# Keys and queries of the first attention projected once and laid out by DMAs, null keys in side-by-side halves, and a new order of the engines' work

## The diff under test

The queries and the keys are each projected once, by one product of 128 columns of weights; ScalarE copies the high half and VectorE subtracts for the low half, both into `hl`. Twelve DMAs for the keys and twelve for the queries, issued by SyncE, each carry 32 rows of 512 f16 numbers from `hl` to their places in `ka4` and `qa4`. GpSimd's masking now waits until all twelve of the keys have landed, and the first peaks also wait for those of the queries. For the null keys, high and low halves stand side by side in `nkx`: the high half of a query meets both in one product of 8 columns, its low half meets the high one in a second product, and VectorE adds the two sums where it copied one before. All five strings of `WEAVE` and the lags of four engines are replaced; the setup of the weights shrinks accordingly.

```diff
--- before.py
+++ after.py
@@ WEAVE (PE's of the five strings) @@
     "PE": (
-        "FPFPFPFFZZZPFPFFFPPFPFFFFPFFFFZZFFFPFPFZFPPZFFFFFPFPFZFPPPFZFPPZFPFZFFZFFPPPPZFPFFFFPZFFPPFZFPZF"
-        "FFPFZZSSFZZFFFZSSFFZFSSFZSSFZFSSZFVZSSFFZSSFVZSSFFZFFSSZFSSZFFFVFZZSSFFFVFZZSSFFVFSSFVZFSSVSSZFF"
-        "FFZVSSFFFVSSFFFVZSSZVSSZZFFFFFVSSFFFFVZZFFPPPPVFFZZFVFFPPVFFFPPFZPFZPFZFFZPFPPFFPFFPFFPFFPPFPFZZ"
-        "ZZZFPPPFFZZZPFFF"),
+        "FZFSSZFFSSZVFZFSSFZFSSZFFZSSFZSSVZFSSVFSSVZZSSFFFFVSSFFFVSSZZVSSVFFFVSSVZSSVZSSZFFFFFVSSFFFFZZSS"
+        "VFFFFFFFZZPPPPVZZVFZZPPVPPZFFZPPZFPPFPZPPFPFFFPPFFFFFFPZZZZZFFPFFFFPPFPFFFPFZZZFPFPFFPFPFFPPFFZZ"
+        "ZPFFFPFFFPFZZFFPFFPFPFFZFFFFFPFFPZFPZFPFPZFPFPFFZFFPZFFFFFZFFFPPPPFFFZFFFFFPPFFFZFFPPFZFPPFZFFSS"
+        "ZZFFZZSSFZFSSZFF"),
...
 LAG = {
-    "SP": {"F": 10, "P": 108, "Z": 116, "S": 80, "V": 32},
+    "SP": {"F": 262, "P": 108, "Z": 232, "S": 80, "V": 32},
     "POOL": {"F": 125, "P": 108, "Z": 116, "S": 80, "V": 32},
-    "PE": {"F": 96, "P": 85, "Z": 120, "S": 81, "V": 32},
-    "ACT": {"F": 94, "P": 84, "Z": 120, "S": 80, "V": 32},
-    "DVE": {"F": 113, "P": 98, "Z": 127, "S": 80, "V": 32},
+    "PE": {"F": 24, "P": 54, "Z": 98, "S": 75, "V": 32},
+    "ACT": {"F": 9, "P": 54, "Z": 87, "S": 58, "V": 32},
+    "DVE": {"F": 62, "P": 68, "Z": 112, "S": 80, "V": 32},
 }
...
-        wa4 = scratch[:, 2048:3072].rearrange("p (k g c) -> p k g c", k=2, g=GR)
+        wa2 = scratch[:, 2048:2048 + 2 * D].rearrange("p (k c) -> p k c", k=2)
         wa_sb = scratch[:, 3072:3072 + 3 * D]
         wfn = scratch[:, 3456:3456 + 3 * D].rearrange("p (k d) -> p k d", k=3)
         dist_i = bias_space[:, 0:S].bitcast(I32)
@@ -196,7 +196,7 @@
 
         ka4 = half(front_space, 0, 2 * S)
         qa4 = half(front_space, 2 * S, 4 * S)
-        ht = half(front_space, 4 * S, 5 * S)
+        hl = half(front_space, 4 * S, 6 * S)
...
-        wa4h = sb("wa4h", [P, 2, GR, P], F16)
-        wa4l = sb("wa4l", [P, 2, GR, P], F16)
+        wa2h = sb("wa2h", [P, 2, D], F16)
+        wa2l = sb("wa2l", [P, 2, D], F16)
...
-        nkh = sb("nkh", [P, NN * H], F16)
-        nkl = sb("nkl", [P, NN * H], F16)
+        nkx = sb("nkx", [P, 2, NN * H], F16)
+        nkh, nkl = nkx[:, 0, :], nkx[:, 1, :]
...
+        STACKS = 16 * GR * REPS
+
+        EACH = {a_proj: 2, a_hi: 2, a_lo: 2, a_stacked: STACKS, a_qstack: STACKS, a_masked: 4, a_keys: 13, xh_ready: 1, xl_ready: 1, xg_ready: 1, va_proj: 1,
                 va_ready: 1, vg_proj: 1, vg_ready: 1, a_filled: len(SLOTS_A), a_peak: len(UNITS_A), a_gpeak: T - 2, a_lift: T,
...
-                done(v.memset(wa4[:], 0.0))
                 for kind, sc in ((0, -WS), (1, WS)):
-                    w = wa_sb[:, kind * D:(kind + 1) * D].rearrange("p (g h d) -> p g h d", g=GR, d=DA)
-                    stack = wa4[:, kind, :, 0:ROWS].rearrange("p g (h r d) -> p g h r d", h=GR, r=REPS)
-                    for g in range(GR):
-                        for r in range(REPS):
-                            ins = v.tensor_scalar(stack[:, g, :, r, :], w[:, g, :, :], sc, None, ALU.mult)
+                    ins = v.tensor_scalar(wa2[:, kind, :], wa_sb[:, kind * D:(kind + 1) * D], sc, None, ALU.mult)
                 done(ins)
-                wv = wa4[:].rearrange("p k g c -> p (k g c)")
-                whv = wa4h[:].rearrange("p k g c -> p (k g c)")
-                wlv = wa4l[:].rearrange("p k g c -> p (k g c)")
-                done(v.tensor_copy(whv, wv))
-                done(v.tensor_tensor(wlv, wv, whv, ALU.subtract))
+                done(v.tensor_copy(wa2h[:], wa2))
+                done(v.tensor_tensor(wa2l[:], wa2, wa2h[:], ALU.subtract))
 
...
+                    def stack(dst, parts, stacked):
+
+                        for r, part in enumerate(parts):
+                            for g in range(GR):
+                                sp.dma_start(dst[r * 32:(r + 1) * 32, g, :], hl[g * 32:(g + 1) * 32, part, :]).then_inc(stacked, 16)
+
                     def front(n):
+                        if n == 8:
+                            sp.wait_ge(a_lo, at(a_lo, 1))
+                            stack(ka4, (0, 0, 1), a_stacked)
+                        if n == 9:
+                            sp.wait_ge(a_lo, at(a_lo, 2))
+                            stack(qa4, (2, 3, 2), a_qstack)
...
-                            pool.wait_ge(a_stacked, at(a_stacked, g + 1))
+                            pool.wait_ge(a_stacked, at(a_stacked, STACKS))
                             for kt in range(3):
...
                         if u == 0:
                             pe.wait_ge(va_ready, at(va_ready, 1))
+                            pe.wait_ge(a_qstack, at(a_qstack, STACKS))
                         if i < 3:
                             pe.wait_ge(a_keys, at(a_keys, 3 * ((h0 + nh - 1) // GR + 1)))
...
                             ins = pe.matmul(SA[:].rearrange("p (h c k) -> p c h k", h=nh, k=P)[:, c, :, :],
-                                            qa4[:, h0 // GR, i * P:(i + 1) * P], km[:, kt % 3, h0:h0 + nh, :],
+                                            qa4[0:ROWS, h0 // GR, i * P:(i + 1) * P], km[0:ROWS, kt % 3, h0:h0 + nh, :],
                                             start=False, stop=True, skip_group_check=True)
...
-                        if 6 <= n < 14:
+                        if 6 <= n < 8:
                             a = n - 6
-                            kind, grp = 1 - a // 4, a % 4
                             pe.wait_ge(xl_ready, at(xl_ready, 1))
-                            if a > 1:
-                                pe.wait_ge(a_stacked, at(a_stacked, a - 1))
-                            product(PROJ_A[a % 2][:], wa4h[:, kind, grp, :], wa4l[:, kind, grp, :], xh_a[:], xl_a[:]
-                                    ).then_inc(a_proj, 1)
+                            product(PROJ_A[a][:], wa2h[:, 1 - a, :], wa2l[:, 1 - a, :], xh_a[:], xl_a[:]).then_inc(a_proj, 1)
...
                     def b_nulls(hf):
                         pe.wait_ge(b_nlo, at(b_nlo, 8 * hf + 8))
                         for i in range(T):
-                            o = Z0[:, i * NN * HH:(i + 1) * NN * HH].rearrange("p (n h) -> p n h", n=NN)
+                            oo = Z0[:, 0:2 * T * NN * HH].rearrange("p (x n i h) -> p i x n h", x=2, i=T, n=NN)[:, i]
+                            o = oo[:, 0]
+                            kk = nkx[:].rearrange("p x (n h) -> p x n h", n=NN)
                             for b in range(4 * hf, 4 * hf + 4):
                                 s = slice(i * P, (i + 1) * P)
-                                oo = o[:, :, 2 * b - HH * hf:2 * b - HH * hf + 2]
-                                kk, kl_ = [x[:].rearrange("p (n h) -> p n h", n=NN)[:, :, 2 * b:2 * b + 2] for x in (nkh, nkl)]
-                                ins = product(oo, kqh[:, Q, b, s], kql[:, Q, b, s], kk, kl_, first=(i == 0 and b == 4 * hf))
+                                at_, of = slice(2 * b - HH * hf, 2 * b - HH * hf + 2), slice(2 * b, 2 * b + 2)
+                                pe.matmul(oo[:, :, :, at_], kqh[:, Q, b, s], kk[:, :, :, of],
+                                          start=(i == 0 and b == 4 * hf), stop=False, skip_group_check=True)
+                                pe.matmul(o[:, :, at_], kql[:, Q, b, s], kk[:, 0, :, of], start=False, stop=False, skip_group_check=True)
                             ins = pe.matmul(o, aug_p[0:DB, hf, :], aug_n[0:DB, :, :], start=False, stop=True, skip_group_check=True)
                         return ins
...
-                        if 6 <= n < 14:
+                        if 6 <= n < 8:
                             a = n - 6
                             act.wait_ge(a_proj, at(a_proj, a + 1))
-                            if a > 1:
-                                act.wait_ge(a_stacked, at(a_stacked, a - 1))
-                            copy(ht[:, a % 2, :], PROJ_A[a % 2][:]).then_inc(a_hi, 1)
+                            copy(hl[:, 2 * a, :], PROJ_A[a][:]).then_inc(a_hi, 1)
...
-                        if 7 <= n < 15:
+                        if 7 <= n < 9:
                             a = n - 7
-                            kind, grp = 1 - a // 4, a % 4
                             v.wait_ge(a_hi, at(a_hi, a + 1))
-                            dst = ka4 if kind else qa4
-                            v.scalar_tensor_tensor(out=dst[:, grp, :], in0=ht[:, a % 2, :], scalar=lo_rows[:, 2 * kind:2 * kind + 1],
-                                                   in1=PROJ_A[a % 2][:], op0=ALU.mult, op1=ALU.add).then_inc(a_stacked, 1)
+                            v.tensor_tensor(hl[:, 2 * a + 1, :], PROJ_A[a][:], hl[:, 2 * a, :], ALU.subtract).then_inc(a_lo, 1)
...
                     def b_null_of(z):
                         hf = z[1]
                         v.wait_ge(b_filled, at(b_filled, SLOTS_B.index(z) + 1))
-                        v.tensor_copy(tops[:, hf, :, :, 0:NN], Z0[:, 0:T * NN * HH].rearrange("p (i n h) -> p i h n", i=T, n=NN)
```

(50 more changed lines are left out.)

## The program it belongs to

```python
def reference(x, ...):                       # x: (16, 512, 128) f32, one sequence at a time in the kernel
    x = x + attn_a(layernorm(x), Wqkv, Wproj)
    x = x + ffn(layernorm(x), W_r, W_k, W_v, mu_r, mu_k)
    x = x + attn_b(layernorm(x), norm_g, norm_b, Wq, Wkv, q_scale, k_scale, null_kv, Wout)
    x = x + ffn(layernorm(x), W_r, W_k, W_v, mu_r, mu_k)
    return x

def attn_a(x, Wqkv, Wproj):                  # 16 heads of 8
    qkv = (x @ Wqkv).reshape(b, s, 3, 16, 8)
    q, k, v = qkv[:, :, 0], qkv[:, :, 1], qkv[:, :, 2]
    att = einsum('bshd,bthd->bhst', q, k) / sqrt(8)
    # allowed: causal and within 128 rows, or causal and col % 64 == 0
    att = softmax(where(allowed, att, -inf))
    return einsum('bhst,bthd->bshd', att, v).reshape(b, s, d) @ Wproj

def attn_b(x, ...):                          # 16 heads of 64, 2 null keys and values for each head
    xn = layernorm(x) * norm_g + norm_b
    q = (xn @ Wq) in heads; k, v = split(x @ Wkv) in heads
    k, v = concat(null keys, k), concat(null values, v)
    q, k = l2norm(q) * q_scale, l2norm(k) * k_scale
    sim = einsum('bhid,bhjd->bhij', q, k) * 8 + slopes * -|j - i|     # causal
    return softmax(sim) @ v in rows of 1024 @ Wout

def ffn(x, W_r, W_k, W_v, mu_r, mu_k):       # mixes each row with the row before it
    return sigmoid(xr @ W_r.T) * (square(relu(xk @ W_k.T)) @ W_v.T)
```

## Where the time went without the edit

| what | before |
|---|---|
| median of 3 executions | 2691.6 us (2685.29 to 2691.62) |
| profiled execution, its own time / its span | 2687.76 us / 2686.0 us |
| TensorE busy (PE) | 2507.0 us, 93% |
| VectorE busy (DVE) | 1964.2 us, 73% |
| ScalarE busy (ACT) | 1754.1 us, 65% |
| GpSimd busy (POOL) | 1471.4 us, 55% |
| mean granted TensorE clock | 0.971 of full speed |
| DMA | 16.42 MB, mean 6 GB/s |

### One profiled run, no edit

How to read it: one execution, slowest core, us unless ns; L and a number is a source line. 1 busy time by engine, 2 the same in 40 slices (tenths; PEclk the granted TensorE clock), 3 DMA queues, 4 the chain that set the end, 5 groups by cost and what they waited for, 6 DMA issues and landing times.

```text
span 2686.0 us, 84556 instructions
## 1 busy us (share of the span) xinstructions
PE 2507.0 (93%) x34932; PEld 1626.1 (61%) x34932; DVE 1964.2 (73%) x4280; ACT 1754.1 (65%) x2775; POOL 1471.4 (55%) x2448
## 2 busy tenths in 40 slices
PE   2769999999999999999999999999999999999977
PEld 0335757657575765757566575756657575665746
DVE  6358595977869587695958769596886959688572
ACT  1246757667675766768577676867767686776755
POOL 3024737556473755647375663746566374656455
PEclk9779999999999999999999999999999999999988
DMA  1000000000000000000000000000000000000000
GB/s 43 1 5 2 7 5 6 6 2 6 6 7 5 7 6 2 6 6 7 5 6 2 6 6 6 7 5 7 2 6 6 6 7 5 6 2 6 2 5 6
DMA packets 20567, 16.42 MB, mean 6 GB/s; under 512 B 1856, under 2 KB 19936, under 8 KB 20064
## 3 DMA queue, kind: packets, MB, share of 16 engines
q1 hardware_dynamic: 20192, 11.02, 1.4%
HBM read 6.82 MB, written 4.19 MB: 4 GB/s over the span
## 4 chain that ended last, share of the span: by engine, by line
PE 70%; DVE 14%; POOL 10%; ACT 3%; issue 2%; DVEq 0%
PE scores_b L1192 11%; POOL km L853 8%; PE out_a L1001 5%; PE scores_a L979 4%; PE peaks_a L943 4%; PE scores_a L982 3%; PE peaks_b L1258 3%; PE scores_b L542 3%; PE peaks_a L947 3%; PE peaks_b L1153 3%; PE scores_b L544 2%; PE scores_b L543 2%; DVE scratch L1619 2%; PE out_b L1224 2%; DVE tops L1638 2%
## 5 line engine op out<-in xcount | busy, mean ns | idle before, releaser
L899 POOL TENSOR_TENSOR pl<-scratch,ph 128x256 f16<-128x256 f32 x1280 | 818.6, 671 | 286.6 <-ACT ph L537 285.9
L853 POOL TENSOR_TENSOR km<-front_space,head_rows 96x256 f16<-96x256 f16 x512 | 302.5, 622 | 503.8 <-PE scores_a L982 378.4
L887 POOL TENSOR_TENSOR kql<-scratch,kqh 128x256 f16<-128x256 f32 x512 | 333.0, 684 | 394.2 <-ACT kqh L537 394.2
L1416 ACT ACTIVATE scratch<-scores_b 128x1024 f32<-128x1024 f32 x320 | 326.7, 1021 | 118.4 <-PE scores_b L1202 99.5
L1638 DVE TENSOR_REDUCE tops<-peaks_b 128x2 f32<-128x1024 f32 (+2 forms) x384 | 320.9, 864 | 77.5 <-PE peaks_b L1162 74.2
L1339 ACT ACTIVATE front_space<-scores_a 128x512 f32<-128x512 f32 x448 | 265.2, 592 | 162.9 <-PE scores_a L982 161.5
L1483 DVE TENSOR_REDUCE amin<-peaks_a 128x2 f32<-128x512 f32 (+1 forms) x448 | 307.0, 685 | 63.5 <-PE peaks_a L947 62.1
L537 ACT ACTIVATE ph<-scratch 128x1024 f16<-128x1024 f32 x320 | 338.0, 1056 | 17.2 <-PE out_b L1226 13.8
L1224 PE MATMUL out_b<-vbh,ph 128*128 128x65 f16 x2560 | 285.7, 194 | 0.0
L1226 PE MATMUL out_b<-vbh,pl 128*128 128x65 f16 x2560 | 285.1, 194 | 0.0
L1225 PE MATMUL out_b<-vbl,ph 128*128 128x64 f16 x2560 | 284.7, 193 | 0.0
(11 more groups left out here) (319 smaller groups left out, 6707.4 us busy)
## 6 DMA issues: line engine op xcount, KB each, us to landing
x_in<-in_L_attn_a_x SPq DMA_DIRECT2D x16, 256.0 KB, 2.9
out<-x_b SPq DMA_DIRECT2D x16, 256.0 KB, 2.3
kqh<-in_L_attn_b_Wkv SPq DMA_DIRECT2D x1, 1024.0 KB, 4.8
scratch<-in_L_attn_b_Wq SPq DMA_DIRECT2D x1, 512.0 KB
wout<-in_L_attn_b_Wout SPq DMA_DIRECT2D x1, 512.0 KB
scratch<-in_L_attn_a_Wqkv SPq DMA_DIRECT2D x1, 192.0 KB
nv_sb<-in_L_attn_b_null_kv SPq DMA_DIRECT2D x12, 4.0 KB
wproj<-in_L_attn_a_Wproj SPq DMA_DIRECT2D x1, 64.0 KB
```

Source lines behind the costliest of these rows:

```text
L853: ins = nc.gpsimd.tensor_tensor(km[0:ROWS, kt % 3, g * GR + j:g * GR + j + 2, :], ka4[0:ROWS, g, kt * P:(kt + 1) * P].unsqueeze(1).broadca ...
L887: ins = nc.gpsimd.tensor_tensor(kql[:, a % 8 // 4, pair_of(a), s], raw[:, a % 8, s], kqh[:, a % 8 // 4, pair_of(a), s], ALU.subtract)
L899: ins = nc.gpsimd.tensor_tensor(pl[:, f % RING, s], pf[:, f % 3, s], ph[:, f % RING, s], ALU.subtract)
L1416: act.activation(pf[:, f % 3, :], Z1[:], ACT.Exp).then_inc(b_exp, 1)
```

## Timing with the edit

The kernel now needs 5.8% more time.

| | before | after |
|---|---|---|
| median of 4 executions | 2689.6 us (2685.3 to 2691.6) | 2843.9 us (2842.0 to 2846.7) |
| ratio to before | 1 | 1.0577, 95% interval 1.0559 to 1.0595 |
| span of the profiled execution | 2686.0 us | 2844.9 us |
| TensorE busy | 2507.0 us, 93% | 2504.8 us, 88% |
| mean granted clock | 0.971 | 0.938 |

A forecast was written before the change was run, and what follows sets the result against it. TensorE was taken to bound the steady part; 63 us from the front and 13 us from the nulls, 76 us together, came off 2691.6 us to give 2615 us, range 2580 to 2685 us.

The forecast's parts named there:

- TensorE sets the time, and removed matmuls come off in full: Steady part: TensorE is busy 164.4 of 168 us, so work taken from it comes off the end almost in full.
- 18 products of 512 columns: Front: eight projections of three products become two, 18 products less per sequence, starts 0.22 us apart, saving 63 us.
- the nulls: Null keys: two products instead of three, starts 0.03 us apart, saving 13 to 15 us if eight columns cost like four.
- 24 DMAs priced as one landing: Ahead of the masking: 24 DMAs of 32 KB per sequence add one landing of about 2.9 us, off TensorE.
- bad case: TensorE waits each sequence for landing and first group's six masks, 6.6 us, 106 us in all: 2721 us; slower given 0.16.
- It stays hidden if the new order leaves other work between: Between projection and peaks: the tight DMA and masking chain costs nothing if other streams' work remains there.
- main uncertainty: Order of steps replaced on all engines, which also sets how the pipeline fills and drains; no separate size given.
- TensorE's rows at 0.98: Steady part: TensorE's granted clock of 0.98, read in a stretch of 168 us before the change.

## Afterwards

### Why the prediction was wrong

The main cause of the outcome: two new stalls of TensorE in each sequence, each with a stretch at half clock behind it. One is the wait for 24 DMAs that a single queue issues one after another, the other a VectorE instruction that the new order sets against a long run of GpSimd. With the 24 DMAs made six with the same bytes in all and the GpSimd run cut by one wait the kernel takes 2668.5 us, with the six DMAs alone 2746.9 us, with the run alone cut 2762.5 us, and with neither 2843.9 us, against 2689.6 us before. The six DMAs leave out that each group of heads gets its own rows; they show what the row of DMAs costs and are not a repair.

- **TensorE sets the time, and removed matmuls come off in full: right.** The forecast took 63 us for 18 products of 512 columns and 13 us for the nulls, 76 us in all, 4.75 us for each sequence. TensorE's work at full clock fell from 151.7 to 147.0 us for a sequence, 4.7 us, a figure good to about half a microsecond. The pair of null products of 8 and 4 columns starts 0.03 us apart, as two of 4 columns did, so the doubled width cost nothing that shows.

- **24 DMAs priced as one landing: the step that failed first.** The forecast took the 2.9 us of a 256 KB load as the price of laying out keys and queries, and even its bad case took one landing and six masks, 6.6 us. A landing was shorter than that, 1.9 us. But the issues do not overlap: 24 at a median of 0.59 us, a few of them longer, made a row of 16.3 us, and TensorE went on 17.6 us after the first issue. The row is set by the number of DMAs and not by their bytes: six DMAs with the same bytes in all, at 0.60 us each, cut the idle time ahead of the first peaks from 101 to 38 us and the whole time by 97 us. The bad case named this place rightly and set the price wrongly: it charged TensorE 6.6 us for each sequence, 2721 us in all; TensorE stood there for about 3.5 us, and yet the time was 2843.9 us, by the half clock behind this stall and by a second stall that the forecast did not have. The Trainium skill, "DMA: Bandwidth & Descriptors", section "Issuing engines are not separate DMA queues", says that the issuing engine's time to start a DMA is usually small relative to the DMA itself; here 0.59 us stands beside a landing of 1.9 us, and 24 in a row made the issue the larger part.

- **"It stays hidden if the new order leaves other work between": the condition did not hold.** TensorE had work of other streams for most of the row of DMAs, and then stood for 3.5 us, since the first peaks wait for keys and queries alike. With the old order on the four computing engines it was worse, 2872.8 us: there GpSimd stood for the keys in its fixed order, 9.5 us in one sequence, with the low halves of the exponentials of another sequence behind them, and TensorE waited 159 us in all for those. So the new order is not the cause by itself; it suits these DMAs a little better than the old one. The old operations in the new order were not run.

- **The new order was named as the main uncertainty, but not how it would bite.** It moved the scaling of the row minima into a run of 20 GpSimd instructions without a gap. The instruction needs 0.17 us where GpSimd is idle; here it stood 5.08 us, to 0.03 us after the end of the run, and the bank that it held back cost TensorE 3.7 us. Cutting the run with a single wait, and changing nothing else, brought the longest down to 0.66 us and the kernel down by 81 us. The Trainium skill, "SBUF — State Buffer", section "Who interferes with whom", says that a `tensor_scalar`, which this instruction is, can in some modes use the pair of ports that VectorE shares with GpSimd, that whoever issues first gets the pair for the whole instruction, and that the other fully blocks. The kernel before agrees, where the same instruction stood for at most 0.585 us, to 0.03 us after the end of the GpSimd instruction that it met; the ports themselves no run here shows. That it can stand through eight GpSimd instructions in a row this section does not tell; the 5.08 us show it. Why it was let in after one GpSimd instruction in other row tiles and not here stays open. One difference is on record: all that stood to the end of the run began 0.51 to 0.53 us into a GpSimd instruction, all that were let in earlier 0.04 to 0.12 us into one. Whether that decides it was not tried.

- **The clock was left out of the sum.** The forecast took TensorE's rows at 0.98 and assumed that they would stay so. Behind each stall of 3.5 to 3.7 us a stretch of 3.4 us ran at 0.51, half clock, which is 1.7 us lost: a stall of TensorE so cost about half as much again as its idle time. In all, half clock cost 6.7 us for a sequence after the change and 1.7 us before: 5.0 us more, about as much as the removed work gave back. Of 88 us at half clock in six sequences 51 us stand behind the two stalls. The other 37 us are a stretch that follows neither stall and that the kernel before has too, about 20 us in six sequences; why it grew was not tried.

- **Why 2668.5 us and not 2615 us with both stalls gone.** The work is down by nearly as much as forecast, to 147.9 us, but TensorE is 6.2 us idle for each sequence instead of 3.6 us, mostly in short waits on VectorE and ScalarE, and 2.4 us are lost to half clock instead of 1.7 us. That gives back most of what the removed work saves. Which places of the order cause it was not tried.

### What to carry to other kernels

Price a row of small DMAs by the number of issues times the time of one issue on its queue, and add one landing at the end; count what must have landed before the first consumer can start, above all where a wait for one part becomes a wait for all. When a fixed order of work is replaced, look for short VectorE instructions on the path that fall into long GpSimd runs, and cut the run with a wait of GpSimd for VectorE's result. On a kernel that TensorE bounds, count with a new stall not only its idle time but the half clock behind it: here 1.7 us behind each 3.5 to 3.7 us.

### What the runs showed of the hardware that was not expected

- A VectorE instruction of 0.17 us stood 5.08 us, through about eight GpSimd instructions of 0.61 to 0.67 us that followed one another without a gap, in fifteen of sixteen sequences; with the run cut it took at most 0.66 us. It was let in after one GpSimd instruction where it began 0.04 to 0.12 us into it, and only at the end of the run where it began 0.51 to 0.53 us into one.
- The issue of a DMA between places of SBUF took a median of 0.59 us at 32 KB and 0.60 us at 128 KB; landing took 1.9 us for the smaller and 2.4 us for the larger.
